# A Mamba block with an expert-choice MoE layer: another order of the last stage (router of the last half first, then the last twelve units of the expert product), and nine tile places in place of fifteen

**Profile.** The page is one execution under the profiler, slowest core; times in us unless marked ns, Lnnn a source line. Parts: engine busy times, 40 slices in busy tenths (PEclk is TensorE's granted clock), DMA queues, the critical chain, the costliest instruction groups (busy, mean ns, idle before and its releaser), DMA issues.

```text
span 2171.5 us, 23468 instructions
## 1 busy us (share of the span) xinstructions
PE 1647.1 (76%) x7564; PEld 1069.4 (49%) x7564; DVE 1933.0 (89%) x2082; ACT 1408.8 (65%) x2123; POOL 1737.2 (80%) x758
## 2 busy tenths in 40 slices
PE   7456666679888988888888888888888777889710
PEld 2234445455555555555555555555555555544200
DVE  7988989999999899999998999999998999920686
ACT  3456757786788778876887678868787778622000
POOL 0578989999999999999999999989999999920000
PEclk9678888889999999999999999999899898899865
DMA  9600224043735374446535563547343734376088
GB/s 366 245 20 16 83 91 149 30 146 113 282 118 167 114 294 136 137 142 249 170 102 171 198 211 113 175 140 264 119 145 113 287 114 129 107 256 218 0 327 349
DMA packets 144475, 358.69 MB, mean 165 GB/s; under 512 B 15842, under 2 KB 18402, under 8 KB 135138
## 3 DMA queue, kind: packets, MB, share of 16 engines
q1 hardware_dynamic: 140610, 343.57, 45.9%
q10 hardware_dynamic: 3744, 13.63, 1.5%
HBM read 310.48 MB, written 46.66 MB: 164 GB/s over the span
## 4 chain that ended last, share of the span: by engine, by line
PE 24%; POOL 24%; DVE 22%; issue 15%; ACT 10%; DMA 4%; ACTq 1%; SPq 0%; DVEq 0%; POOLq 0%
POOL states L1244 14%; DVE states L997 12%; POOL states L1232 8%; PE pM L651 7%; PE pY L590 6%; ACT pDec L787 4%; PE pA L558 3%; DVE states L982 2%; DVE u L972 2%; PE pA L567 2%; PE pD L632 1%; ACT L771 1%; PE pY L586 1%; DMA bbc<-x_scratch 1%; POOL dtu L1223 1%
## 5 line engine op out<-in xcount | busy, mean ns | idle before, releaser
L1244 POOL TENSOR_TENSOR states<-states,cbc 128x2048 f32<-128x2048 f32 x256 | 1161.0, 4538 | 31.2 <-DVE states L997 20.7
L787 ACT ACTIVATE pDec<-steps,an 128x512 f32<-128x512 f32 x1024 | 684.5, 687 | 406.5 <-DVE states L997 401.7
L590 PE MATMUL pY<-con,states 128*128 128x128 f32 x4096 | 584.7, 305 | 186.9 <-POOL states L1244 186.8
L590 PEld LDWEIGHTS pY<-con,states 128*128 128x128 f32 x4096 | 539.7, 159 | 305.5 <-POOL states L1244 244.3
L997 DVE TENSOR_TENSOR_SCAN states<-pDec,carry,states 128x512 f32<-128x512 f32 x512 | 626.0, 1265 | 25.3 <-ACT pDec L787 24.7
L997 DVE TENSOR_TENSOR_SCAN states<-pDec,states 128x512 f32<-128x512 f32 x512 | 594.9, 1204 | 40.9 <-ACT pDec L787 40.7
L1232 POOL TENSOR_TENSOR states<-dtu,bbc 128x1024 f32<-128x1024 f32 x192 | 454.8, 2369 | 69.2 <-PE pY L590 53.7
L651 PE MATMUL pM<-wk,xfT 128*128 128x512 f32 x896 | 456.6, 626 | 5.9 <-DMA wk<-in_expert_w 3.1
L982 DVE TENSOR_TENSOR states<-pU,bbc 128x1024 f32<-128x1024 f32 x320 | 385.0, 1203 | 6.2 <-DMA bbc<-bc_scratch 3.8
L558 PE MATMUL pA<-ctx_sb,win 128*128 128x512 f32 x448 | 232.0, 666 | 65.8 <-issue 33.0
L651 PEld LDWEIGHTS pM<-wk,xfT 128*128 128x128 f32 x896 | 158.8, 203 | 103.0 <-issue 85.3
(11 more groups left out here) (175 smaller groups left out, 1406.2 us busy)
## 6 DMA issues: line engine op xcount, KB each, us to landing
wk<-in_expert_w SPq DMA_DIRECT2D x448, 256.0 KB, 4.4
bbc<-bc_scratch SPq DMA_DIRECT2D x32, 1024.0 KB, 7.4
cbc<-bc_scratch SPq DMA_DIRECT2D x32, 1024.0 KB, 9.6
sz<-in_x SPq DMA_DIRECT2D x34, 512.0 KB, 6.0
xt<-in_x SPq DMA_DIRECT2D x15, 1024.0 KB, 6.0
win<-in_winT SPq DMA_DIRECT2D x58, 256.0 KB, 2.6
x_scratch<-xt SPq DMA_DIRECT2D x14, 1024.0 KB, 6.2
xr<-x_scratch SPq DMA_DIRECT2D x28, 512.0 KB, 4.2
```

Source lines behind the costliest of these rows:

```text
L590: mm = pe.matmul(pY[:, eT(t)], states[g % NST][:, i, eT(t)], ident, start=False, stop=(q == QG - 1 and i == QN - 1 and t == TT - 1), is_tr ...
L787: nc.scalar.activation(pDec[bank_of(h, k)][:], dt[e % 2], ACT.Exp, scale=an[:, k:k + 1]).then_inc(s_dec, 1)
L1244: nc.gpsimd.tensor_tensor(st, st, cbc[:, QW * q:QW * (q + 1), :], ALU.mult).then_inc(s_hc, 1)
```

**Timings so far.**

- median of 3 runs: 2173.29 us (2172.3 to 2173.31)
- profiled execution: 2173.36 us, span 2171.5 us
- busy share of the span: DVE 89%, POOL 80%, PE 76%, ACT 65%
- DVE, last addition of x2: ends at 1917.6 us
- PE, units and logits up to the last score: to 2011.6 us
- search, 30 steps: 2014.2 to 2071.1 us (1.87 us from one step to the next)
- selection: 2071.1 to 2079.1 us
- scaling of 32 tiles: 2079.1 to 2168.4 us

**Computes.**

```python
def _L0_ffn_ref(x, router_w, router_b, expert_w, expert_b):
    xf = x.reshape(bs, h)                       # 4096 x 1024, layernorm of x2
    logits = xf @ router_w + router_b
    S = _softmax(logits, axis=-1)               # 4096 x 16
    G, idx = jax.lax.top_k(S.T, k)              # k = 256 tokens for each expert
    tokens = xf[idx]
    out = jnp.einsum('ekh,hd->ekd', tokens, expert_w) + expert_b
    weighted = G[..., None] * out
    y = jnp.zeros((bs, h), dtype=x.dtype).at[idx.reshape(-1)].add(weighted.reshape(-1, h))
    return y.reshape(b, s, h)
...
x = x + jnp.tanh(g_xattn[0]) * mamba(ctx_1024, _layernorm(x, axis=-1), ...)
x = x + jnp.tanh(g_ffn[0]) * _L0_ffn_ref(_layernorm(x, axis=-1), ...)
```

**Change tried.**

- The slotted rounds end 8 slots after the last half, when four units of the half before the last ("LATE") are done. Then come the logits of LATE's last two tiles and of the whole last half, with the transposes over four PSUM banks and the copies shared between ACT and DVE. The logits of four tiles are copied at once.
- The 12 units that are left (96 steps, weights resident in SBUF) run after the search has begun: two steps in each search step (60), the other 36 behind the selection's matmuls, while tiles are scaled.
- A search step has two dependent DVE operations between count and next compare, where there were three.
- Tiles have nine places, not 15, all loaded ahead of the search. ACT issues the later loads, and the first of these stand behind its copies of units 9, 10 and 11 (counted from 0), three tiles after each. LATE's last two product tiles stay on the chip and don't come back from DRAM.

```diff
...
-SLOTTED = 2
+REST = 8
+SLOTTED = 4
 NRING, NPIECE = 5, 3
 
-NSLOT, NEARLY = 15, 9
+NSLOT = 9
+NBACK = (NC - 1) * TT - 2
...
-        product_last = tiles_of(wk) + [xr[0][:], xr[1][:]]
-        p_last = [*pDec, pM]
-        back = [x for t in (cbc, pairs[2], pairs[3], u[0], sz, bbc, u[1]) for x in tiles_of(t)]
+        product_end = {LATE: [None, None, xr[0][:], xr[1][:]],
+                       LAST: tiles_of(wk)[:2] + [winb[:].rearrange("p i k t -> p (i k t)"), dtub[:].rearrange("p i t -> p (i t)")]}
+        p_turn = [pD, pA, pDec[0], pDec[1]]
+        p_end = [pM, pDec[2], pDec[0], pDec[1]]
+        units_end = [(LATE, i) for i in range(SLOTTED, 2 * TT)] + [(LAST, i) for i in range(2 * TT)]
+        back = [x for t in (cbc, pairs[2], pairs[3], u[0], sz) for x in tiles_of(t)]
         pr, x2b = back[0::2], back[1::2]
...
+                if h < LATE or (h == LATE and i < SLOTTED * E):
...
-            for h in range(NC, NC + 2):
-                half(h)
+            half(NC, REST)
+            store_unit(LATE, SLOTTED - 1)
...
-            for i in range(NEARLY):
-                load_back(i)
-
-            sp.wait_ge(s_moe, n(NC, 2 * TT * E, 0))
-            for i in range(NEARLY, NSLOT):
+            for i in range(NSLOT):
...
-                slot = i % NSLOT if h < NC - 1 else NSLOT
-                sp.dma_start(out[h, t * P:(t + 1) * P, :], product_last[t] if h == NC - 1 else pr[slot]).then_inc(s_st[slot], 16)
+                slot = i % NSLOT if i < NBACK else NSLOT
+                sp.dma_start(out[h, t * P:(t + 1) * P, :], pr[slot] if i < NBACK else product_end[h][t]).then_inc(s_st[slot], 16)
             for i in range(NSLOT):
-                sp.wait_ge(s_st[i], 16 * len(range(i, NC * TT - TT, NSLOT)))
-            sp.wait_ge(s_st[NSLOT], 16 * TT)
+                sp.wait_ge(s_st[i], 16 * len(range(i, NBACK, NSLOT)))
+            sp.wait_ge(s_st[NSLOT], 16 * (NC * TT - NBACK))
...
+            def turn_end(h, f):
+                t = f // 2
+                pe.wait_ge(s_xf, n(h, TT, t + 1))
+                if h == LATE:
+                    pe.wait_ge(s_sp, n(NC, E, 0))
+                    pe.wait_ge(s_szs, n(NC, E, 0))
+                    pe.wait_ge(s_xfT, n(h, 2 * TT, 6))
+                    pe.wait_ge(s_lga, n(h, TT, 2))
+                elif f < 2:
+                    pe.wait_ge(s_scan, n(NC, NU, 0))
+                elif f < 4:
+                    pe.wait_ge(s_xfT, n(LAST, 2 * TT, 0))
+                elif f % 2:
+                    pe.wait_ge(s_xfTv, f // 2 - 1)
+                else:
+                    pe.wait_ge(s_xfT, n(LAST, 2 * TT, f // 2 - 1))
+                bank = p_turn[(f - 6 if h == LATE else f + 2) % 4]
+                for k in range(4):
+                    mm = pe.transpose(bank[:, eT(k)], xr[t % 2][:, eT(4 * (f % 2) + k)], ident)
+                mm.then_inc(s_xfp, 1)
+            def logits_end(h, t):
+                if h == LATE:
+                    pe.wait_ge(s_pe, n(h, 2 * TT, SLOTTED))
+                    pe.wait_ge(s_xfT, n(h, 2 * TT, 2 * t + 2))
+                else:
+                    pe.wait_ge(s_bmd, n(NC, len(DVE_GROUPS), 0))
+                    pe.wait_ge(s_xfT, n(LAST, 2 * TT, t + 1))
+                    pe.wait_ge(s_xfTv, t + 1)
+                dst = (pM if h == LATE else pU)[:, t * NX:(t + 1) * NX]
+                pe.matmul(dst, one[:], rb[:], start=True, stop=False)
+                for f in range(2):
+                    piece = piece_of(h, 2 * t + f)
+                    for k in range(4):
+                        mm = pe.matmul(dst, piece[:, k, :], rw[:, 4 * f + k, :], start=False, stop=(f == 1 and k == 3))
+                mm.then_inc(s_lgm, 1)
...
+                if h == LAST or (h == LATE and f >= 6):
+                    piece = u[1][:, f, :] if h == LAST else dtub[:, f - 6]
+                    return piece.rearrange("p (k t) -> p k t", k=4)
...
-                if h == NC - 1:
+                wait(pe, s_wk[c % NRING], 16 * (c // NRING + 1))
+                pe.matmul(pM[:], piece_of(h, 2 * t + k // 4)[:, k % 4, :], wk[:, c % NRING, :],
+                          start=(k == 0), stop=(k == E - 1)).then_inc(s_moe, 1)
+            def product_end_step(j):
+                unit, k = divmod(j, E)
+                h, i = units_end[unit]
+                t, hh = divmod(i, 2)
+                if j == 0:
                     pe.wait_ge(s_wres, 16 * E)
-                    weights = wres[:, k, hh * 512:(hh + 1) * 512]
-                else:
-                    wait(pe, s_wk[c % NRING], 16 * (c // NRING + 1))
-                    weights = wk[:, c % NRING, :]
-                pe.matmul(bank[:], piece_of(h, 2 * t + k // 4)[:, k % 4, :], weights, start=(k == 0), stop=(k == E - 1)) \
-                    .then_inc(s_moe, 1)
+                if k == 0:
+                    pe.wait_ge(s_pe, n(LATE, 2 * TT, SLOTTED + max(unit - len(p_end) + 1, 0)))
+                pe.matmul(p_end[unit % len(p_end)][:], piece_of(h, 2 * t + k // 4)[:, k % 4, :],
+                          wres[:, k, hh * 512:(hh + 1) * 512], start=(k == 0), stop=(k == E - 1)).then_inc(s_moe, 1)
...
-            for h in range(NC + 2):
+            for h in range(NC):
                 half(h)
+            half(NC, REST)
+            logits_end(LATE, 2)
+            turn_end(LATE, 6)
+            turn_end(LATE, 7)
+            turn_end(LAST, 0)
+            turn_end(LAST, 1)
+            logits_end(LATE, 3)
+            for t in range(1, TT):
+                turn_end(LAST, 2 * t)
+                turn_end(LAST, 2 * t + 1)
+                logits_end(LAST, t - 1)
+            logits_end(LAST, TT - 1)
 
             pe.wait_ge(s_sto, n(NC, 1, 0))
             pe.wait_ge(s_mask, 16)
@@ -723,14 +790,11 @@
             mm.then_inc(s_srt, 1)
 
 
-            pe.wait_ge(s_scan, n(NC, NU, 0))
-            pe.wait_ge(s_pe, n(NC - 1, 2 * TT, 2 * SLOTTED))
-            rest = range(SLOTTED * 2 * E, 2 * TT * E)
             for i in range(BITS):
-                pe.wait_ge(s_b, i * 4 + (2 + 2))
+                pe.wait_ge(s_b, 2 + 3 * i + 2)
                 pe.matmul(pD[:, 0:1], same_expert, small[:, 0:1], start=True, stop=True).then_inc(s_cnt, 1)
-                for k in rest[i * len(rest) // BITS:(i + 1) * len(rest) // BITS]:
-                    product_step(NC - 1, k, p_last[k // E % len(p_last)])
+                product_end_step(2 * i)
+                product_end_step(2 * i + 1)
             pe.wait_ge(s_sel, 3)
             pe.matmul(pD[:, 2:3], same_expert, small[:, 1:2], start=True, stop=True)
             pe.matmul(pD[:, 4:5], earlier, cum[:, T - 1:T], start=True, stop=True).then_inc(s_sp2, 1)
@@ -738,6 +802,8 @@
             for j in range(TT):
                 mm = pe.matmul(pY[:, j * NC:(j + 1) * NC], sele[:, eT(j)], seg_of, start=True, stop=True)
             mm.then_inc(s_sp2, 1)
+            for j in range(2 * BITS, len(units_end) * E):
+                product_end_step(j)
...
+            def xfT_late(f):
+                act.wait_ge(s_xfp, n(LATE, 2 * TT, f + 1))
+                act.wait_ge(s_bmp, n(NC, len(POOL_GROUPS), 0))
+                nc.scalar.copy(dtub[:, f - 6], p_turn[f - 6][:]).then_inc(s_xfT, 1)
+            def xfT_last(f):
+                act.wait_ge(s_xfp, n(LAST, 2 * TT, f + 1))
+                if f == 0:
+                    act.wait_ge(s_skip, n(NC, E, 0))
+                nc.scalar.copy(u[1][:, f, :], p_turn[(f + 2) % 4][:]).then_inc(s_xfT, 1)
+            def unit_out(h, i):
                 done = n(h, 2 * TT, i)
                 wait(act, s_moe, E * (done + 1))
-                if h == NC - 1:
-                    t = i // 2
-                    if t >= 2:
-                        act.wait_ge(s_xfp, n(NC, 2 * TT, 0))
-                    dst = product_last[t][:, i % 2 * 512:(i % 2 + 1) * 512]
+                wait(act, s_pw, 16 * done)
+                nc.scalar.copy(stg[:], pM[:]).then_inc(s_pe, 1)
+            def unit_end(j):
+                h, i = units_end[j]
+                act.wait_ge(s_moe, E * (n(h, 2 * TT, i) + 1))
+                if j == 0:
+                    act.wait_ge(s_xfp, n(NC, 2 * TT, 0))
+                nc.scalar.copy(product_end[h][i // 2][:, i % 2 * 512:(i % 2 + 1) * 512], p_end[j % len(p_end)][:]) \
+                    .then_inc(s_pe, 1)
+            def logits_end(h):
+                act.wait_ge(s_lgm, n(h, TT, TT))
+                if h == LAST:
+                    act.wait_ge(s_sto, n(h, 1, 0))
+                    nc.scalar.copy(lg[:].rearrange("p t s -> p (t s)"), pU[:, 0:TT * NX]).then_inc(s_lga, TT)
                 else:
-
-                    wait(act, s_pw, 16 * done)
-                    dst = stg[:]
-                nc.scalar.copy(dst, bank[:]).then_inc(s_pe, 1)
...
-            for h in range(NC + 2):
+            for h in range(NC):
                 half(h)
-            for i in range(2 * SLOTTED, 2 * TT):
-                unit_out(NC - 1, i, p_last[i % len(p_last)])
-
-
```

(203 more changed lines are left out.)

1 line of the change is left out of this document (removed).

**Forecast.** The prediction took the end as a chain of PE (units and logits), search, then DMA-limited scaling. Scaling starting 47 us earlier and lasting 14 us longer gave -33 us: 2138 us in the span, 2139 forecast, range 2122 to 2156.

**After the run.** The kernel now needs 1.8% less time.

The changed kernel takes 2134.01 us (median of 4 runs, 2133.07 to 2134.51) against 2172.8 us for the kernel before in the same measurement: ratio 0.9822, 95% interval 0.9805 to 0.9839. The profiled execution has a span of 2131.5 us where the one before had 2171.5.

The account below looks back on a forecast made before the run.

Parts of the forecast that it names:

- Scores complete near 1954 us: Ahead of the search: logits, transposes and softmax without most product steps end near 1954, so the search starts about 57 us earlier.
- PE paces the search: Search: two product steps and the sum make 2.08 us a step, 62.5 us plus 4 at half clock, against 56.8.
- Scaling starts near 2032 us: After the unchanged selection: scaling of the tiles starts near 2032 instead of 2079, 47 us gained.
- the search term: Search paced by PE: 62.5 us with 4 us more at half clock, against 56.8, so 9.5 us given back.
- ACT issues no load before it has copied unit 9: Scaling: the later loads wait for that copy, about 20 us after scaling starts, near 2052.
- Then the DMA sets the time: Scaling from 2052: 18.9 MB in, about 9.4 MB out at some 401 GB/s, 70.5 us; last five tiles 15.5 more.
- The way to slower: Search: denser steps granted half clock, 4.1 us each, unit 9 near 2125, end about 2212 us; chance of slower 0.03.
- -47 + 14 us: Whole end: 47 us gained by the earlier start of scaling, 14 us lost in longer scaling, -33 us in sum.

**Why the prediction was right.**

The kernel went from 2172.8 to 2134.01 us, 38.8 us by the medians. The main cause: 64 product steps of PE no longer stand between the last scan and the search. The scores are complete at 1954.6 instead of 2011.6 us of the trace. Of these 57.0 us, 5.2 arose ahead of the changed part; the other 51.8 are the change's, with 0.6 more in turning the scores, and 17.6 are given back: 4.1 in the search, 13.5 in the scaling. From GpSimd's last product with B (a late operation of the scans) to the end, a stretch in which the lead from before drops out, the kernel before takes 275.2 us in each of two traces and the changed one 240.4. That is 34.8 us; the medians differ by 38.8, and what the other 4 us are stays open.

With only these 64 steps put back ahead of the search, and all else left as changed, that stretch took 279.1 us, and the kernel 2170.87 us against 2169.84 for the kernel before on the same chip. So no gain is left without the order of the steps. The rest of the change nets 3.9 us to the bad in that trace when it stands alone: 2.8 us more up to the first compare, where the logits, moved together, run at half clock; 6.3 us less in the search by the shorter step; 7.5 us more in the scaling, with nine places in place of 15 and two product tiles kept on the chip, whose shares no run separates.

Forecast were 2139 us, 2122 to 2156; measured 2134.01. Step by step:

- **Scores complete near 1954 us.** Measured 1954.6, but that is luck, as four errors offset each other. Six tiles of logits were priced at 2.2 us each, as at full clock. The first took 0.39 + 1.89 = 2.3 us, the other five 0.54 + 3.52 = 4.1 us, 9.4 us more in all, because the granted clock in that stretch was 0.50, the 1.2 GHz level, though PE was busy for 25.63 of 26 us with transposes and 16-column matmuls. The clock had been 1.00 through the first tile; it fell between 1922 and 1923 us, while PE stood 2.14 us waiting for ACT's layernorm. In the kernel before, the five tiles of logits that ran among product steps took 1.89 us at granted clock 1.00, and the last one, behind transposes and a short wait, 3.54 us at 0.50. Which of these holds the clock down (the wait, the transposes or the 16-column matmuls) no run here separates. Ten groups of four transposes, priced at 0.5 us each, took 8.3 us instead of 5. For the rest, the softmax and ACT's layernorm, the forecast left some 13 us; they stood in PE's way for only 5.7. And the changed kernel's trace was 5.2 us ahead before the changed part begins (last product with B at 1891.1, not 1896.3 us). That is most likely spread: the same point lay at 1894.0 in a second trace of the kernel before, and at 1890.1 with only the change's allocation in it, which left the time where it was (ratio 1.0, interval 0.9991 to 1.001).
- **PE paces the search.** Right: with two product steps per search step, PE is busy 52 of 52 us. Its size was off: 2.08 us a step forecast, 1.94 measured (1.82 for two product steps and 0.12 for the sum, which had been put at twice that). The search took 61.0 us instead of 66.5. DVE's shortened chain is hidden here: with its third operation put back, DVE's wait for the sum fell from 0.74 to 0.55 us and the search took 61.2 us. The short chain does set the pace where PE has one product step to do: 1.68 us a step with one, where the kernel before had 1.87.
- **Scaling starts near 2032 us.** It started at 2025.5, 6.5 us earlier, nearly all of it the search term.
- **ACT issues no load before it has copied unit 9.** Right in mechanism and size: 20 us after scaling starts forecast, 18.7 measured, in which the DMA moved 175 GB/s. With one product step per search step, scaling started 10.3 us earlier and the first load came 15.9 us later: DVE stood 30.2 us waiting for one tile, and the kernel took 2149.9 us. With these loads issued from the copy of unit 8 on, one unit earlier, they came 5.8 us sooner in the stage and the stage shrank by 2.9 us: in those 5.8 us the DMA had been moving stores at 201 GB/s, about half of its later 406.
- **Then the DMA sets the time.** Forecast 70.5 us for 28.3 MB at 401 GB/s and 15.5 us for the last five tiles, together 86. Measured 66.0 us at 406 GB/s (26.8 MB) and 21.3 us, together 87.3: seven tiles were left when DVE's last wait for a load ended, not five, as the last two loads bring x2 alone and land before they are needed. Two readings of the kernel before were off as well: the stretch that was to give 401 GB/s shows 393, and its last five tiles took 16.6 us, not 15.5. The scaling as a whole came out as forecast, 106 us, because its parts missed to opposite sides.
- **The way to slower** was half clock in the search. It held for the first search step (3.62 us for two product steps) and for part of the second (2.81 us), then the granted clock was 1.00.

The sum was -47 + 14 us. The trace shows -53.5 + 13.5; without the 5.2 us of lead it is -48.3 + 13.5. So the mechanism held and both terms came out near, but their closeness is in part luck: in the first, logits and transposes were 12.7 us too cheap, against some 7 us too much for what stands between them and a search 5.5 us too dear; in the second, the last tiles were 5.8 us too cheap, against 5.8 us too much ahead of them.

**What to carry to other kernels.**

When a serial stage (here a search with tiny operations) leaves an engine idle, ask which long work is needed only after it, and put just so much of it into each step that this engine and the chain take about the same time; going from one product step to two lengthened the search from 1.68 to 1.94 us a step and still took 15.4 us off the end (240.4 against 255.8 us from the last product with B). Look at what else stands in the queue of the engine that drains this work: a load that waits in program order behind a copy starts as late as that copy, and the stage that feeds on it ends later, however early it began. Price matmuls by a row of the same mix, not only of the same shape.

**What the runs showed of the hardware.**

- A busy PE is not one at full clock: 25.63 us busy of 26 at granted clock 0.50 with transposes and 16-column matmuls, 52.0 of 52 at 1.00 with 512-column matmuls. The clock had fallen from 1.00 while PE waited 2.14 us for ACT's layernorm. After the softmax and the turn of the scores the first four records of product steps took 3.62 us, later ones 1.82 us.
- One core moved 406 GB/s over 66 us, loads and stores together, and 420 GB/s over 61.3 us with the loads one unit earlier; a 512 KB load then took 14 to 19 us from issue to landing in the changed kernel (medians by tile; 20.4 us for the last one that DVE waited for). The Trainium skill's page "HBM Reference", section "Specifications (TRN2)", says that a core that streams alone goes well above its share of 358 GB/s, to about 425; the traces agree, with 406 and 420.
